# One weight load moved to the GpSimd queue, and gate and up matmuls of a MoE group interleaved over four PSUM banks

## The chip, the cores and the metric

The kernel runs on all eight NeuronCores of one Trainium2 chip, one batch element of 2048 tokens on each core. Every core runs the same program; no data goes between them. The cores form two dies of four (cores 0 to 3 and 4 to 7). The metric is device time in microseconds (us) of the slowest core.

## What is computed

Two layers over x of shape (8, 2048, 1024). Layer 0 adds causal attention and a mixture of experts (MoE) to the residual; layer 1 adds gated linear attention, a second MoE and a shared gated MLP. Both MoEs are dense: every expert works on every token, and the router's weight is zero for all but two experts of a token. The part that the change touches:

```python
# layer 0: E=8, D=1024, DFF=4096, t = 2048 tokens of a core
for e in range(E):
    h = silu(xt @ W1[e] + b1[e]) * (xt @ W2[e] + b2[e])
    y = y + (h @ W3[e] + b3[e]) * cw[:, e:e + 1]
# layer 1: E=8, D=1024, F=1408, the same without biases
g = silu(einsum('td,edf->etf', x, w_gate)) * einsum('td,edf->etf', x, w_up)
expert_out = einsum('etf,efd->etd', g, w_down)
```

## The kernel before

**The program and its order.** `Prog.emit` records instructions into one list for each engine; `build` writes them out in that order, each with its semaphore waits in front. A `Buf` holds the last write and the readers of a buffer, and waits are made from those. `p.dma(eng, ...)` (L106) puts a DMA issue into the list of the engine that is named: "sync" is the SP queue, "scalar" the queue of ScalarE (ACT), "gpsimd" that of GpSimd (POOL). So a DMA issue on "scalar" stands in line with ScalarE's activations: it is reached once everything before it in that list has been started, and its own waits are met. It doesn't wait for the activation ahead of it to end, only for it to be issued.

**mm_group** (L312) records a run of matmuls. The first one waits until all PSUM banks of the run are free. Each waits for its own operands. Only the last one raises TensorE's semaphore, and only it marks the banks as written and the operands as read: an engine that wants one of these banks waits for the whole run.

**moe** (L718) is called twice, for layer 0 (name f0, `dff` 4096) and layer 1 (name f1, `dff` 1408). For each of 8 experts and each of two chunks `ch` of 1024 tokens there is an up phase and a down phase.

*Up phase*: a loop over `nj` = 32 (layer 0) or 11 (layer 1) slices `j` of 128 hidden columns; I call the work of one j a group. A group loads two weight tiles of 128x1024 bf16, `wb1` (gate, W1) and `wb2` (up, W2), out of a ring of four pairs (`wbuf`). Its 32 matmuls of 128x512 are at L788, in four `mm_group`s of 8, one for each bank: gate tokens 0 to 511 (si=0), gate tokens 512 to 1023 (si=1), then up si=0 and up si=1. Even j use banks 0 to 3, odd j banks 4 to 7. Then for si=0 and si=1: a Silu by ScalarE into the scratch `hscr` (L804, in layer 1 L817), and a multiply by VectorE of `hscr` with the up bank into `h` (L809, in layer 1 L821). There is one `hscr`, so the second Silu waits for the first multiply.

*Where the weights come from*: in chunk 0 of layer 0, and in both chunks of layer 1, f32 weights are loaded by "gpsimd", cast to bf16 on the way. In layer 0 the "sync" queue also writes them back to the DRAM tensors `w1bf` and `w2bf`. In chunk 1 of layer 0 both tiles are read from these, both on "scalar". These two issues stand at the head of iteration j, so in ScalarE's list they follow the second Silu of group j-1.

*Down phase* (L862): two passes of 512 tokens over k = 0 to nj-1, eight banks, h times the W3 tile. It begins when all of `h` is written (one `Buf`). In layer 0 the W3 tiles come over "gpsimd" in the first pass of chunk 0 and from `w3bf` over "scalar" in the other three passes; in layer 1 the 11 tiles of an expert are loaded once, at j=2 of chunk 0. L876 adds the bias row of layer 0, L889 adds to the residual.

Layer 1's shared MLP (`swiglu`, L1218) has a loop of its own and isn't touched.

Of the kernel before, what the change touches and what calls it, by code (L numbers as in the profile page):

```python
# [19 lines left out]
DT = 8  # L20
# [187 lines left out]
def build_core_program(T, parts, dbg=None):  # L208
# [43 lines left out]
    with es:  # L252
# [23 lines left out]
        if "L0" in parts:  # L276
            xnT = ln_phase(c, layer=0)
            l0b = c.ar.alloc(2 * 8, "l0br")
            p.dma("sync", l0b.f32(0, 128, 0, 8), c.consts[:, 0:8], writes=[l0b.buf])
            rtile, rfini = router_prep(c, xnT, c.Wr, with_bias=True, sigma_scale=1.0,  # L280
                                       brap=l0b.f32(0, 128, 0, 8), brbuf=l0b.buf,
                                       bank_of=lambda t: 7)
            attn0(c, xnT, qi_hook=rtile)
            rfini()
            c.ar.freer(l0b)
            moe(c, xnT, dff=DFF0, wg=c.W1, wu=c.W2, wd=c.W3,
                router_w=None, sigma_scale=1.0, bias=True, name="f0")
            fold_bufs(xnT, xnT.tbufs)
            c.ar.freer(xnT)
# [22 lines left out]
def mm_group(c, bank_ids, mms, tail=None):  # L312
    p = c.p
    seq = list(mms) + list(tail or [])
    n = len(seq)
    banks = [c.BP[b] for b in bank_ids]
    for i, (fn, reads) in enumerate(seq):
        p.emit("tensor", fn, reads=reads,
               writes=(banks if i == n - 1 else []),
               war=(banks if i == 0 else ()),  # L320
               sem=(None if i < n - 1 else ""),
               first=(i == 0), last=(i == n - 1))
# [84 lines left out]
def xn_tiles(xnT, t0, t1):  # L407
    return xnT.tbufs[t0 // 128:(t1 + 127) // 128]
# [309 lines left out]
def moe(c, xnT, dff, wg, wu, wd, router_w, sigma_scale, bias, name):  # L718
    p, ar, T, TT = c.p, c.ar, c.T, c.TT
# [12 lines left out]
    nj = dff // 128  # L732
    CH = min(1024, T)
# [7 lines left out]
    nsub = max(CH // 512, 1)  # L741
    sub = CH // nsub
    for e in range(NE):
# [4 lines left out]
        for ch in range(nch):  # L748
            t0 = CH * ch
            for j in range(nj):  # L750
                if wd_res is not None and ch == 0 and j == 2:
                    for k in range(nj):
                        wsrc = bass.AP(wd.tensor, wd.offset + e * dff * D + 128 * k * D,
                                       [[D, 128], [1, D]])
                        c.p.dma("gpsimd", wd_res.bf(0, 128, 1024 * k, 1024 * (k + 1)),
                                wsrc, writes=[wd_res.buf], war=[wd_res.buf])
                wb1 = wbuf[(j % 4) * 2]
                wb2 = wbuf[(j % 4) * 2 + 1]
                src1 = bass.AP(wg.tensor, wg.offset + (e * nj + j) * 128 * D,
                               [[D, 128], [1, D]])  # L760
                src2 = bass.AP(wu.tensor, wu.offset + (e * nj + j) * 128 * D,
                               [[D, 128], [1, D]])
                if nch > 1 and dff == DFF0:
                    if ch == 0:
                        p.dma("gpsimd", wb1.bf(0, 128, 0, 1024), src1,
                              writes=[wb1.buf], war=[wb1.buf])
                        p.dma("sync", c.w1bf[e * nj + j], wb1.bf(0, 128, 0, 1024),
                              reads=[wb1.buf], writes=[c.Bw1bf[e * nj + j]])
                        p.dma("gpsimd", wb2.bf(0, 128, 0, 1024), src2,
                              writes=[wb2.buf], war=[wb2.buf])  # L770
                        p.dma("sync", c.w2bf[e * nj + j], wb2.bf(0, 128, 0, 1024),
                              reads=[wb2.buf], writes=[c.Bw2bf[e * nj + j]])
                    else:
                        p.dma("scalar", wb1.bf(0, 128, 0, 1024), c.w1bf[e * nj + j],
                              reads=[c.Bw1bf[e * nj + j]], writes=[wb1.buf], war=[wb1.buf])
                        p.dma("scalar", wb2.bf(0, 128, 0, 1024), c.w2bf[e * nj + j],
                              reads=[c.Bw2bf[e * nj + j]], writes=[wb2.buf], war=[wb2.buf])
                else:
                    p.dma("gpsimd", wb1.bf(0, 128, 0, 1024), src1,
                          writes=[wb1.buf], war=[wb1.buf])  # L780
                    p.dma("gpsimd", wb2.bf(0, 128, 0, 1024), src2,
                          writes=[wb2.buf], war=[wb2.buf])
                bk = 0 if (j % 2 == 0) else 4
                for mat, wb in ((0, wb1), (1, wb2)):
                    for si in range(nsub):
                        bank = bk + mat * nsub + si
                        mm_group(c, [bank],
                                 [(lambda t, d=d, t0=t0, si=si, wb=wb, bank=bank: t.matmul(  # L788
                                     c.P[bank][:, 0:sub],
                                     wb.bf(0, 128, 128 * d, 128 * (d + 1)),  # L790
                                     xnT.bf(0, 128, T * d + t0 + sub * si,
                                            T * d + t0 + sub * (si + 1)),
                                     start=(d == 0), stop=(d == DT - 1)),
                                   [wb.buf] + xn_tiles(xnT, t0 + sub * si,
                                                       t0 + sub * (si + 1)))
                                  for d in range(DT)])
                for si in range(nsub):
                    b1k = bk + si
                    b2k = bk + nsub + si
                    if bias:  # L800
                        b1ap = l0c.f32(0, 128, 8 + 32 * e + j, 9 + 32 * e + j)
                        b2ap = l0c.f32(0, 128, 264 + 32 * e + j, 265 + 32 * e + j)
                        p.emit("scalar", lambda s, b1k=b1k, b1ap=b1ap:
                               s.activation(hscr.f32(0, 128, 0, sub),  # L804
                                            c.P[b1k][:, 0:sub], AF.Silu,
                                            bias=b1ap, scale=1.0),
                               reads=[c.BP[b1k], l0c.buf], writes=[hscr.buf])
                        p.emit("vector", lambda v, j=j, si=si, b2k=b2k, b2ap=b2ap:
                               v.scalar_tensor_tensor(  # L809
                                   out=h.bf(0, 128, CH * j + sub * si,  # L810
                                            CH * j + sub * (si + 1)),
                                   in0=c.P[b2k][:, 0:sub], scalar=b2ap,
                                   in1=hscr.f32(0, 128, 0, sub),
                                   op0=ALU.add, op1=ALU.mult),
                               reads=[c.BP[b2k], hscr.buf, l0c.buf], writes=[h.buf])
                    else:
                        p.emit("scalar", lambda s, b1k=b1k: s.activation(  # L817
                            hscr.f32(0, 128, 0, sub), c.P[b1k][:, 0:sub],
                            AF.Silu, bias=0.0, scale=1.0),
                               reads=[c.BP[b1k]], writes=[hscr.buf])  # L820
                        p.emit("vector", lambda v, j=j, si=si, b2k=b2k: v.tensor_mul(  # L821
                            h.bf(0, 128, CH * j + sub * si, CH * j + sub * (si + 1)),
                            hscr.f32(0, 128, 0, sub), c.P[b2k][:, 0:sub]),
                               reads=[c.BP[b2k], hscr.buf], writes=[h.buf])
# [3 lines left out]
            for ps in range(npass):  # L828
                pt0 = t0 + PTOK * ps
                mms = {b: [] for b in range(2 * ntt)}  # L830
                first_use = (ch == 0 and ps == 0)
                for k in range(nj):
# [16 lines left out]
                    for tt4 in range(ntt):  # L849
                        for hf in range(2):  # L850
                            bank = tt4 * 2 + hf
# [3 lines left out]
                            else:  # L855
# [10 lines left out]
                                wap, start=(k == 0), stop=last_k),  # L866
# [5 lines left out]
                if bias:  # L872
                    for tt4 in range(ntt):
                        for hf in range(2):
                            bank = tt4 * 2 + hf
# [4 lines left out]
                                start=False, stop=True),  # L880
                                   reads=[c.ones.buf, b3row.buf],
                                   writes=[c.BP[bank]], first=False, last=True)
                for tt4 in range(ntt):
                    tglob = pt0 // 128 + tt4
                    cwap = c.cw.f32(0, 128, NE * tglob + e, NE * tglob + e + 1)
                    for hf in range(2):
                        bank = tt4 * 2 + hf
# [484 lines left out]
```

How the kernel before makes its waits and increments, by code:

```python
        def run(e_obj, eng):  # L120
            k = known[eng]
            for waits, fn, inc in self.recs[eng]:
                for (s, cnt) in waits:
                    if k.get(s, -1) < cnt:
                        e_obj.wait_ge(self.sems[s], cnt)
                        k[s] = cnt
                ins = fn(e_obj)
                if inc is not None:
                    s, amt = inc
                    ins.then_inc(self.sems[s], amt)
```

## Time and profile before

| what | value |
|---|---|
| time of the runs shown (2) | 11954.53 and 12609.84 us, median 12282.19 us |
| profiled execution | 12233.45 us |
| its span (first to last instruction, core 1) | 12231.9 us |
| spans of cores 0 to 3 | 12167.3 to 12231.9 us, granted TensorE clock 0.811 to 0.819 |
| spans of cores 4 to 7 | 11591.7 to 11660.6 us, granted TensorE clock 0.873 to 0.878 |

The profile is of core 1. Its span falls into layer 0's norm and attention (to 656 us), layer 0's MoE (656 to about 7520 us), layer 1's norm, gate and router (to 8037 us), layer 1's MoE (to about 10620 us), the shared MLP and the linear attention (to the end). PE is TensorE's matmuls, PEld its weight loads, DVE VectorE, ACT ScalarE, POOL GpSimd; a q behind the name is the engine's queue. The granted clock (PEclk) is the share of 2.4 GHz that TensorE was given in a stretch: 0.5 is the lower level, 1.2 GHz. Values between come from a mix, or from a limit on a whole die. Two executions of one program differ in how long each die spends under that limit; this is why a sum of this kind is made against the profiled execution's own time.

### The profile page before, as it was taken

The numbers are of one execution on the slowest core, as the hardware profiler recorded it, in microseconds if no ns is written. First come the engines' busy times: TensorE is split into PE (matmuls) and PEld (weight loads), VectorE is DVE, ScalarE is ACT, GpSimd is POOL, SyncE is SP. The second block draws the span as 40 slices with busy tenths as digits, with TensorE's granted clock in tenths as the row PEclk, the third lists the DMA queues.
The fourth block names the chain that finished last, engine by engine and source line by source line (L and its number), as shares of the span: only waits on it lengthen the run. The fifth ranks groups of instructions, "written<-read, shape, count | busy, mean of one in ns | idle before, by whom it ended". The sixth has DMA issues, their size and how long they took to land.

```text
span 12231.9 us, 133140 instructions; the slowest of 8 cores (11591.7 to 12231.9 us)
## 1 busy us (share of the span) xinstructions
PE 10031.4 (82%) x41720; PEld 4244.2 (35%) x41720; DVE 2286.5 (19%) x4339; ACT 1140.2 (9%) x1859; POOL 714.4 (6%) x1359
## 2 busy tenths in 40 slices
PE   5688898988988989989989986268888888997555
PEld 2443343433433433333333332123333333333222
DVE  2211111111111111111111112521111111112444
ACT  1210011101100110010010010000000000000000
POOL 0010010000100100100100100000000000000000
PEclk9899998999999999777887886567777777787565
DMA  2073471552743725614614612122223322233000
GB/s 49 1 139 90 107 154 57 138 130 67 149 105 90 161 67 125 132 52 116 133 55 115 135 54 71 31 44 44 44 48 48 48 43 45 33 68 85 9 9 33
DMA packets 515761, 954.89 MB, mean 78 GB/s; under 512 B 59776, under 2 KB 59792, under 8 KB 514960
## 3 DMA queue, kind: packets, MB, share of 16 engines
q0 software_dynamic: 192960, 350.89, 19.9%
q10 hardware_dynamic: 193824, 352.93, 9.6%
q1 hardware_dynamic: 128304, 242.55, 5.4%
q8 instruction: 367, 6.01, 0.2%
q14 instruction: 306, 2.51, 0.1%
HBM read 1073.08 MB, written 223.87 MB: 106 GB/s over the span
## 4 chain that ended last, share of the span: by engine, by line
PE 70%; DMA 15%; DVE 9%; issue 5%; ACT 1%; DVEq 0%; POOL 0%; POOLq 0%; SPq 0%; ACTq 0%
PE P L788 40%; PE P L862 18%; DMA arena<-w1bf 5%; PE P L1247 3%; DMA arena<-W 3%; DMA arena<-w_down 3%; DMA w3bf<-arena 2%; PE P L1013 2%; DVE arena L809 2%; PE P L1286 1%; PE P L1174 1%; DVE xres L889 1%; PE P L331 1%; PE P L614 1%; DVE arena L1090 1%
## 5 line engine op out<-in xcount | busy, mean ns | idle before, releaser
L788 PE MATMUL P<-arena 128*128 128x512 bf16 x22016 | 5550.0, 421 | 841.1 <-DMA arena<-w1bf 488.4
L788 PEld LDWEIGHTS P<-arena 128*128 128x128 bf16 x22016 | 2311.3, 106 | 4075.6 <-issue 2977.9
L862 PE MATMUL P<-arena 128*128 128x512 bf16 x11008 | 2795.6, 419 | 248.8 <-DMA arena<-W 150.7
L862 PEld LDWEIGHTS P<-arena 128*128 128x128 bf16 x11008 | 1146.5, 105 | 1896.9 <-issue 1344.0
L809 DVE SCALAR_TENSOR_TENSOR arena<-P,arena 128x512 bf16<-128x512 f32 x1024 | 768.9, 751 | 3771.0 <-PE P L788 3739.7
L804 ACT ACTIVATE arena<-P,arena 128x512 f32<-128x512 f32 x1024 | 703.6, 687 | 6017.9 <-PE P L788 3971.7
L889 DVE SCALAR_TENSOR_TENSOR xres<-P,arena,xres 128x512 f32<-128x512 f32 x512 | 366.7, 747 | 2855.5 <-PE P L876 2150.9
L331 PE MATMUL P<-arena 128*128 128x128 bf16 x904 | 109.1, 294 | 529.8 <-DVE arena L492 234.0
L114 POOL DMA_DIRECT2D arena<-W x768 | 405.6, 530 | 2173.1 <-PE P L788 1369.7
L821 DVE TENSOR_TENSOR arena<-arena,P 128x512 bf16<-128x512 f32 x352 | 242.3, 688 | 1474.1 <-PE P L788 1473.2
L817 ACT ACTIVATE arena<-P 128x512 f32<-128x512 f32 x352 | 210.2, 597 | 2313.2 <-PE P L788 1532.9
L1247 PE MATMUL P<-arena 128*128 128x512 bf16 x1408 | 372.2, 438 | 5.5 <-DMA arena<-sw_gate 5.5
L1013 PE MATMUL P<-arena 128*128 128x512 bf16 x768 | 253.1, 505 | 121.5 <-DVE arena L1037 76.6
L331 PEld LDWEIGHTS P<-arena 128*128 128x128 bf16 x904 | 82.0, 132 | 557.6 <-issue 557.6
L114 POOL DMA_DIRECT2D arena<-crow x9 | 4.5, 500 | 4140.5 <-PE P L876 3738.6
L1247 PEld LDWEIGHTS P<-arena 128*128 128x128 bf16 x1408 | 153.6, 109 | 223.9 <-issue 223.9
L1286 PE MATMUL P<-arena 128*128 128x512 bf16 x704 | 197.7, 446 | 19.5 <-DVE xres L1302 6.9
L1013 PEld LDWEIGHTS P<-arena 128*128 128x128 bf16 x768 | 90.5, 121 | 283.7 <-issue 281.4
L114 POOL DMA_DIRECT2D arena<-w_gate x176 | 94.2, 535 | 1104.1 <-PE P L788 1032.5
L917 PE MATMUL P<-arena 128*128 128x512 bf16 x256 | 73.3, 447 | 89.2 <-DMA arena<-Wgate 74.8
L555 PE MATMUL P<-arena 128*128 128x128 bf16 x1024 | 88.9, 258 | 55.6 <-ACT arena L561 36.0
L1080 PE MATMUL P<-arena 64*128 64x128 bf16 x256 | 45.6, 275 | 98.5 <-DVE arena L1090 68.8
(134 smaller groups left out, 2429.7 us busy)
## 6 DMA issues: line engine op xcount, KB each, us to landing
arena<-W POOLq DMA_DIRECT2D x768, 256.0 KB, 5.1
arena<-w3bf ACTq DMA_DIRECT2D x768, 256.0 KB, 2.6
w1bf<-arena SPq DMA_DIRECT2D x256, 256.0 KB, 4.3
w2bf<-arena SPq DMA_DIRECT2D x256, 256.0 KB, 4.2
w3bf<-arena SPq DMA_DIRECT2D x256, 256.0 KB, 4.3
arena<-w1bf ACTq DMA_DIRECT2D x256, 256.0 KB, 2.6
arena<-w2bf ACTq DMA_DIRECT2D x256, 256.0 KB, 2.8
arena<-w_gate POOLq DMA_DIRECT2D x176, 256.0 KB, 3.6
```

The costliest lines, as they stand in the source:

```text
L114: self.emit(eng, lambda e: e.dma_start(dst, src), reads=reads, writes=writes, war=war, sem=s, amt=16, extra_waits=waits)
L331: lambda t, dst=dst, src=src: t.transpose(dst, src, c.ident.bf(0, 128, 0, 128)),
L788: [(lambda t, d=d, t0=t0, si=si, wb=wb, bank=bank: t.matmul(c.P[bank][:, 0:sub], wb.bf(0, 128, 128 * d, 128 * (d + 1)), xnT.bf(0, 128, T * ...
L804: s.activation(hscr.f32(0, 128, 0, sub), c.P[b1k][:, 0:sub], AF.Silu, bias=b1ap, scale=1.0),
L809: v.scalar_tensor_tensor(out=h.bf(0, 128, CH * j + sub * si, CH * j + sub * (si + 1)), in0=c.P[b2k][:, 0:sub], scalar=b2ap, in1=hscr.f32(0 ...
L817: p.emit("scalar", lambda s, b1k=b1k: s.activation(hscr.f32(0, 128, 0, sub), c.P[b1k][:, 0:sub], AF.Silu, bias=0.0, scale=1.0), reads=[c.B ...
L821: p.emit("vector", lambda v, j=j, si=si, b2k=b2k: v.tensor_mul(h.bf(0, 128, CH * j + sub * si, CH * j + sub * (si + 1)), hscr.f32(0, 128, ...
L862: pt0=pt0, t0=t0, last_k=last_k: t.matmul(c.P[bank][:, 0:512], h.bf(0, 128, CH * k + (pt0 - t0) + 128 * tt4, CH * k + (pt0 - t0) + 128 * ( ...
L889: cwap=cwap: v.scalar_tensor_tensor(out=c.xres(tglob)[:, 512 * hf:512 * (hf + 1)], in0=c.P[bank][:, 0:512], scalar=cwap, in1=c.xres(tglob) ...
L1013: mms.append((lambda t, d=d, col=col, s3=s3, gi=gi: t.matmul(c.P[s3][:, 0:512], xncT.bf(0, 128, 1024 * gi + 128 * d, 1024 * gi + 128 * (d ...
L1247: [(lambda t, d=d, g0=g0, g1=g1, wb=wb, bank=bank: t.matmul(c.P[bank][:, 0:g1 - g0], wb.bf(0, 128, 128 * d, 128 * (d + 1)), xnT.bf(0, 128, ...
L1286: bank=bank, pt0=pt0: t.matmul(c.P[bank][:, 0:512], hreg.bf(0, 128, T * k + pt0 + 128 * tt4, T * k + pt0 + 128 * (tt4 + 1)), w3b.bf(0, 128 ...
```

## The change

Two edits in the up phase of `moe`.

1. In chunk 1 of layer 0 the load of `wb1` from `w1bf` is issued by "gpsimd" in place of "scalar". The load of `wb2` from `w2bf` stays on "scalar".
2. In both layers the four `mm_group`s of a group become one, over four banks. Its order is: for each of the 8 slices d of the contraction, gate si=0, gate si=1, up si=0, up si=1. The number and size of the matmuls stay.

```diff
                     else:
-                        p.dma("scalar", wb1.bf(0, 128, 0, 1024), c.w1bf[e * nj + j],
+                        p.dma("gpsimd", wb1.bf(0, 128, 0, 1024), c.w1bf[e * nj + j],
                               reads=[c.Bw1bf[e * nj + j]], writes=[wb1.buf], war=[wb1.buf])
                         p.dma("scalar", wb2.bf(0, 128, 0, 1024), c.w2bf[e * nj + j],
                               reads=[c.Bw2bf[e * nj + j]], writes=[wb2.buf], war=[wb2.buf])
...
-                for mat, wb in ((0, wb1), (1, wb2)):
-                    for si in range(nsub):
-                        bank = bk + mat * nsub + si
-                        mm_group(c, [bank],
-                                 [(lambda t, d=d, t0=t0, si=si, wb=wb, bank=bank: t.matmul(
...
-                                  for d in range(DT)])
+                banks = [bk + mat * nsub + si for mat in range(2) for si in range(nsub)]
+                mms = []
+                for d in range(DT):
+                    for mat, wb in ((0, wb1), (1, wb2)):
+                        for si in range(nsub):
+                            bank = bk + mat * nsub + si
+                            mms.append((lambda t, d=d, si=si, wb=wb, bank=bank, t0=t0:
+                                        t.matmul(
...
+                                start=(d == 0), stop=(d == DT - 1)),
+                                        [wb.buf] + xn_tiles(xnT, t0, t0 + CH)))
+                mm_group(c, banks, mms)
```

## Rows read from the trace of the kernel before

**Rows 1.** The page, part 1: busy time of TensorE, share of the span, instructions.
```profile
PE 10031.4 (82%) x41720; PEld 4244.2 (35%) x41720; DVE 2286.5 (19%) x4339; ACT 1140.2 (9%) x1859; POOL 714.4 (6%) x1359
```
**Rows 2.** Waits of TensorE's matmuls: engine, line, waited for, total us, times, longest.
```profile
PE P L788 <- DMA arena<-w1bf: 488.4, 248, 2.4
PE P L788 <- DMA arena<-w_gate: 294.6, 9, 35.1
```
**Rows 3.** Stretches of core 1: us, busy and count by engine, PEclk, DMA share, GB/s.
```profile
core 1: us, PE busy (x) PEld busy (x) DVE busy (x) ACT busy (x) POOL busy (x), PEclk, DMA share, GB/s
656.00:878.60 222.60, 222.60 (x1024) 100.34 (x1022) 47.30 (x63) 45.25 (x65) 31.66 (x60) 0.99 0.83 160
1027.70:1353.00 325.30, 259.71 (x1025) 106.11 (x1024) 51.79 (x70) 43.97 (x64) 0.00 (x0) 0.90 0.16 51
5214.00:5550.00 336.00, 281.54 (x1024) 110.51 (x1024) 51.67 (x70) 43.91 (x64) 0.00 (x0) 0.79 0.16 49
6622.00:6892.00 270.00, 270.00 (x1024) 111.36 (x1021) 47.31 (x63) 43.97 (x64) 31.66 (x60) 0.81 0.66 131
7054.00:7386.00 332.00, 278.56 (x1023) 109.73 (x1022) 51.27 (x69) 43.91 (x64) 0.00 (x0) 0.80 0.16 50
```
**Rows 4.** Chain that ended last, in time: one group of layer 0, chunk 1.
```profile
1036.76 7.04 PE P L788 x24
...
1043.96 0.76 DVE arena L809
...
1044.81 0.04 ACT arena L804
...
1044.88 2.62 DMA arena<-w1bf
1047.50 0.14 issue
```
**Rows 5.** Timeline of the same group: start, us, engine, line, operation, [idle before <-releaser].
```profile
1036.76 8.75 PE L788 MATMUL P<-arena 128*128 128x512 bf16 x32 [1.99 <-DMA arena<-w1bf]
1044.81 0.69 ACT L804 ACTIVATE arena<-P,arena 128x512 f32<-128x512 f32 x1 [4.78 <-DVE arena L809]
1044.88 0.33 ACTq L114 DMA_DIRECT2D arena<-w1bf  x1
1045.29 0.40 ACTq L114 DMA_DIRECT2D arena<-w2bf  x1
```
**Rows 6.** Timeline of PE, three groups later.
```profile
1069.30 7.07 PE L788 MATMUL P<-arena 128*128 128x512 bf16 x32 [2.10 <-DMA arena<-w1bf]
```
**Rows 7.** Timeline of layer 1's up phase: one ACT to DVE step.
```profile
8046.72 0.60 ACT L817 ACTIVATE arena<-P 128x512 f32<-128x512 f32 x1 [2.97 <-DVE arena L821]
8047.56 0.69 DVE L821 TENSOR_TENSOR arena<-arena,P 128x512 bf16<-128x512 f32 x1 [0.93 <-ACT arena L817]
```
**Rows 8.** Timeline of PE: down phases begin (layer 0 chunk 0, chunk 1, layer 1).
```profile
879.84 1.47 PE L862 MATMUL P<-arena 128*128 128x512 bf16 x6 [1.22 <-DVE arena L809]
...
1356.19 2.29 PE L862 MATMUL P<-arena 128*128 128x512 bf16 x5 [3.25 <-DMA arena<-w3bf]
...
8167.54 2.79 PE L862 MATMUL P<-arena 128*128 128x512 bf16 x10 [1.01 <-DVE arena L821]
```
**Rows 9.** Chain that ended last, in time: steps into a down phase.
```profile
878.84 0.76 DVE arena L809
879.60 0.24 issue
```
**Rows 10.** Stretches of core 1 with stalls of other kinds, columns as in rows 3.
```profile
200.00:600.00 400.00, 268.25 (x1977) 163.46 (x1976) 89.53 (x276) 87.57 (x223) 4.23 (x8) 0.82 0.04 6
...
11000.00:12000.00 1000.00, 642.98 (x3200) 286.20 (x3199) 349.62 (x1060) 29.55 (x50) 19.90 (x38) 0.63 0.13 32
```
**Rows 11.** The page, part 6: a weight load of chunk 0, size and us to landing.
```profile
arena<-W POOLq DMA_DIRECT2D x768, 256.0 KB, 5.1
```
**Rows 12.** Lines of PEld, weight loads of L788: busy us, mean ns, idle before.
```profile
L788 PEld LDWEIGHTS P<-arena 128*128 128x128 bf16 x22016 | 2311.3, 106 | 4075.6 <-issue 2977.9
```

More of the change, by code:

```diff
@@ L783, in moe @@
                 bk = 0 if (j % 2 == 0) else 4
-                for mat, wb in ((0, wb1), (1, wb2)):
-                    for si in range(nsub):
-                        bank = bk + mat * nsub + si
-                        mm_group(c, [bank],
-                                 [(lambda t, d=d, t0=t0, si=si, wb=wb, bank=bank: t.matmul(
[L789 to L795, printed above, removed]
-                                  for d in range(DT)])
+                banks = [bk + mat * nsub + si for mat in range(2) for si in range(nsub)]
[6 more added lines that the diff above has]
+                                        t.matmul(
+                                c.P[bank][:, 0:sub],
+                                wb.bf(0, 128, 128 * d, 128 * (d + 1)),
+                                xnT.bf(0, 128, T * d + t0 + sub * si,
+                                       T * d + t0 + sub * (si + 1)),
+                                start=(d == 0), stop=(d == DT - 1)),
+                                        [wb.buf] + xn_tiles(xnT, t0, t0 + CH)))
+                mm_group(c, banks, mms)
                 for si in range(nsub):
```

## The prediction

> **What bounds the kernel now.** I read the page first: TensorE is busy for 10031.4 us, 82% of the span, and every other engine for under a fifth of it [rows 1]. So time is lost or won only by what TensorE waits for, and by its clock. The waits of TensorE's matmuls come next. The largest is that of L788 for `arena<-w1bf`: 488.4 us in 248 waits, so 1.97 us each, and 248 is 31 groups in each of 8 experts [rows 2]. The second, 294.6 us in 9 waits, belongs to the starts of layer 1's experts, where 11 tiles of w_down are in front of the next gate tile on one queue. The change doesn't move those.
>
> The stretches show what the first wait costs in all. A chunk 0 of layer 0 (1024 matmuls, 32 groups) takes 222.6 us at a granted clock of 0.99, which is 6.96 us a group; the chunk 1 of the same expert takes 325.3 us at 0.90, which is 10.17 us a group [rows 3]. Of these 3.2 us the wait is 2.0. The other 1.1 to 1.2 is clock: after the stall some groups take 7.07 us and others 8.75 [rows 5, 6]. The chain of waits in chunk 1 gives the reason for the stall: the matmuls, the first multiply on VectorE (L809), the second Silu on ScalarE (L804), and 0.07 us after that Silu has started the issue of w1bf, which lands 2.62 us later [rows 4]. The load of group j+1 is held back by ScalarE's list, and not by a full ring of buffers. The DMA engines are 0.16 busy there [rows 3]. The load isn't late for lack of bandwidth.
>
> In the timeline of this group its 32 matmuls begin at 1036.76 and end at 1045.51. The second Silu has started at 1044.81 and w1bf is issued at 1044.88, 0.63 us *before* the group ends; w2bf goes out at 1045.29 [rows 5]. That order is possible because the up si=0 bank is complete a quarter of a group before the end.
>
> **Edit 1, w1bf on the GpSimd queue.** In chunk 1 POOL has nothing else to do (0.00 us busy [rows 3]); the w1bf load there waits only for its buffer, which group j-4 has used. So wb1 is there three groups ahead, and its wait of 2.0 us goes to nothing. Even if it took 5.1 us to land, as the casting loads of chunk 0 do [rows 11], over 20 us of matmuls cover it. ScalarE is rid of one issue, so w2bf is issued 0.41 us earlier relative to the Silu ahead of it (1045.29 against 1044.88 [rows 5]). But w2bf is still behind the second Silu of the group before. Until now it was needed only in the middle of a group, 16 matmuls late. The question is what edit 2 does to that.
>
> **Edit 2, one run over four banks.** Two things follow. First, wb2 is needed by the third matmul of a group in place of the seventeenth. Second, no bank is handed over before the group's last matmul. Silu, multiply, Silu, multiply then lie one behind another after the end E of a group:
>
> - E to first Silu 0.15 us (the last matmul before L809 ends at 1043.80, L809 starts at 1043.96 [rows 4]); Silu 0.69 [rows 5]; hand-over to VectorE 0.24 (8046.72 + 0.60 to 8047.56 [rows 7]); multiply 0.76, hand-over to ScalarE 0.09, issue of the DMA 0.07 [rows 4]: w2bf is issued at E + 2.00.
> - It lands 2.62 us later, and TensorE goes on after another 0.14 [rows 4]: at E + 4.76.
>
> What is late next is therefore w2bf, and later than w1bf is now. TensorE can do two matmuls of the next group (0.22 us each) and then stands for 4.3 us. The period without any loss of clock is 4.76 us and 30 matmuls of 7.07/32 us [rows 6], 6.63: 11.4 us, against 7.07 + 2.0 = 9.1 now.
>
> **The clock.** Now a group costs 10.17 where 9.1 would do: the 1.68 us between the 8.75 and the 7.07 us group [rows 5, 6] is paid in about 0.65 of the groups, after a stall of 2 us. No row shows a regular stall of 4.3 us, so I bound it. Below: no loss at all, 11.4 us. Above: the granted clock of 0.63 of a later stretch in which TensorE is busy 64% of the time [rows 10] gives 11.4/0.63 = 18.1 (the lost share of the clock times the period is what is added; for the present case 9.1 + 0.10 x 10.17 = 10.1, which fits). Between them, the attention's stretch, busy 67% at a clock of 0.82 [rows 10], gives 11.4/0.82 = 13.9. I take the loss as twice the present one, since the stall is twice as long: 2 x 0.65 x 1.68 = 2.2, so **13.6 us a group**.
>
> The Trainium skill ("TensorE: Matmul & The Clock Gate", section "HAM oscillation — how this bites in real kernels") says that a tile whose DMA wait is long against its own matmuls lets the array fall back to the low clock, and that every such tile then starts cold. By that rule each group pays at least one 1.68: 13.1 us or more, where the sum has 13.6. It speaks against this change; the trace agrees so far as two thirds of the groups pay today.
>
> **Chunk 1, the sum.** Five experts have a chunk 1 like the first, 10.17 us a group; the last three, at a granted clock near 0.8, take 336 and 332 us, so 10.4 [rows 3]. 31 groups x (5 x 3.43 + 3 x 3.2) = **+829 us**.
>
> **The ends of up phases.** The down phase wants all of h. In chunk 0 of layer 0 TensorE now waits 1.22 us [rows 8]. After the change it is 2.00 - 0.07 to the second Silu, 0.69, 0.24, multiply 0.76 and issue 0.24 [rows 9]: 3.86, +2.6. Before chunk 1's down phase the wait is for w3bf, issued behind the last Silu: from 0.64 before the end to 2.0 after, +2.6 on 3.25 [rows 8]. In layer 1 (Silu 0.60, multiply 0.69 [rows 7]) it is 3.5 against 1.01 [rows 8]: +2.5. 16 x 2.6 + 16 x 2.5 = **+82 us**, and for the clock after these longer gaps I take 1 us in 24 of the 32: **+24**. Nothing else is due to the handing over by fours: a bank set is used again one whole group later (6.96 us), and the four steps after E take 3.6.
>
> **At nothing.** In chunk 0 of layer 0 and in layer 1, wb1 and wb2 are both loaded ahead by POOL; wb1 is now released half a group later, 3.5 us, of some 20 us lead. At an expert's start, wb2 is wanted sooner than it lands: under 1 us, 8 times, **+6**. The weight loads are as many as before; at 106 ns each [rows 12] they hide under matmuls of 221 ns. If that cover were gone, chunk 0 could not run 1024 matmuls in 222.6 us [rows 3], so equal weights one behind another save nothing.
>
> **Sum**: 829 + 82 + 24 + 6 = 941. On the profiled execution, 12233.45 + 941 = **13174 us**. That execution is 49 us under the median of the two runs shown; they lie at 11954.5 and 12609.8, so on the faster one the sum would be 12896, on the slower 13551.
>
> **The rivals.**
>
> *The clock loses no more than now* (1.1 us a group). Period 12.5: 31 x (5 x 2.33 + 3 x 2.1) = 556, with the 82 and 6: 12878 us. For it: the fall of the clock may be the same one, only inside a longer stall. Against it: the groups that escape today would hardly do so after a stall twice as long.
>
> *Faster: w2bf is in time.* Then chunk 1 would run like chunk 0: 6.96 and, limited, 270/32 = 8.44 us a group [rows 3]. 31 x (5 x 3.2 + 3 x 2.0) = 682 less, plus 106 of the ends: 11657 us. Its place is the issue of w2bf, and it decides once that issue comes 2.5 us or more before E. By the chain it comes 2.0 after, and no other row puts it sooner: the second Silu's bank is handed over with the last matmul. It needs my reading of `mm_group` to be wrong.
>
> *The limited die recovers.* With TensorE idle more, dense stretches of the limited die might be granted 0.99 in place of 0.81, as chunk 0 of the first expert was against that of the seventh: 222.6 against 270 us [rows 3]. The spans of cores 4 to 7 are some 600 us shorter than core 1's. At most that much comes off: 12570 us, still slower. For it: the load falls. Against it: chunks at 0.8 with 2 us stalls have not lifted it so far. The same page of the Trainium skill (Part 1, the note on the peak-current limiter) says that dense matmuls on three or more cores of a die bring such a limit; all eight cores stay dense in chunk 0 and the down phases, so by that rule it stays.
>
> *The change doesn't do what it says*: w1bf stays late on POOL. Nothing in chunk 1 stands before it there, and w2bf would still set the pace. The time is the same 13174.
>
> **How the numbers follow.** The forecast 0.65; clock as now 0.17; the limited die recovers 0.12; w2bf in time 0.03; something that balances, within 2%, 0.03. A measurement of this kernel can tell about 2%, 245 us, from no change. Faster 0.03, same 0.03, slower 0.94. The range goes from 12600 (the recovered die, or the no-more-clock-loss rival on the faster of the two runs shown, 12600) to 13600 (the sum on the slower, and 15.3 us a group on the profiled one). The full bound of 18.1 us a group would give 14600 and is left out as under 1 in 10.
>
> **What the profile after would show.** L788's wait for w1bf gone, and in its place one for w2bf, 248 times, some 4.3 us each, about 1060 us. Chunk 1 of the first expert at about 430 us in place of 325.3, with a granted clock near 0.75 to 0.8. The first Silu of a group only after the group's 32nd matmul; w2bf issued 2.0 us after it. Down phases beginning 3.5 to 3.9 us behind the last L788. Chunk 0 at 223 us as before. I am wrong if w2bf is issued before the end of a group, if L788 in chunk 1 has no wait over 3 us, or if a group takes more than 16 us or less than 12.

## The result, and the profile after

The changed kernel takes 13271.72 us at the median (12540.41 to 13647.71, 11 runs), against 12266.22 (11703.55 to 12726.18, 10 runs) of the kernel before. The ratio in that first comparison was 1.036 [1.027, 1.046]. A later run of edit 2 alone gave 1.092 [1.085, 1.098]. A whole die can spend part of an execution at a granted clock of 0.81 where the other has 0.99, and in the first comparison even the best run of the kernel before, 11703.55, was by its length in part so limited (the same kernel reached 11473.34 later), while the best of the changed kernel, 12540.41, was not. The medians of that first comparison are 8.2% apart and the best executions 7.2%; which executions its 1.036 rests on can't be read off, because the core spans of the kernel before are not on record there.

So I compare dies that were not limited, called undisturbed below. The profiled execution of the changed kernel is one: 12544.79 us, cores from 12460.8 to 12543.2.

| undisturbed dies | cores span, us |
|---|---|
| before (13 dies in the runs beside order_only and changed_again, below) | 11398 to 11497 |
| changed (both dies of the profiled execution, 4 dies in changed_again) | 12461 to 12543 |

That is 1055 us or 9.2% between the middles of the two rows. The kernel is slower, and by more than the first ratio says.

The page of the changed kernel, part 1 (columns as in rows 1):

```profile
PE 9494.8 (76%) x41720; PEld 4120.6 (33%) x41720; DVE 2284.6 (18%) x4339; ACT 1143.3 (9%) x1859; POOL 852.1 (7%) x1615
```

TensorE's share went from 82% to 76% [rows 1]; its busy time is lower as well, since core 1 of the kernel before was limited for more than half of its span and this core was not. The waits of TensorE's matmuls after the change (L791 is L788 of before, L864 is L862):

```profile
PE P L791 <- DMA arena<-w2bf: 1132.4, 248, 5.5
PE P L791 <- DMA arena<-w_gate: 306.4, 9, 37.1
```

The wait for w1bf is gone and one for w2bf stands in its place, the same 248 times, 4.57 us each in place of 1.97 [rows 2]. The stretches of core 7, first expert, chunk 0 and chunk 1, and the last expert's chunk 1:

```profile
core 7: us, PE busy (x) PEld busy (x) DVE busy (x) ACT busy (x) POOL busy (x), PEclk, DMA share, GB/s
652.50:875.60 223.10, 222.69 (x1024) 100.20 (x1024) 46.53 (x62) 44.00 (x63) 31.67 (x60) 0.99 0.73 160
1035.80:1469.10 433.30, 291.01 (x1024) 113.23 (x1024) 49.03 (x66) 42.73 (x62) 15.02 (x28) 0.79 0.13 36
...
7667.80:8101.20 433.40, 292.94 (x1024) 113.72 (x1024) 49.05 (x66) 42.72 (x62) 15.03 (x28) 0.78 0.13 36
```

Chunk 0 is as before (222.6 us); chunk 1 takes 433.3 us where it took 325.3 [rows 3]: 13.54 us a group, at a granted clock of 0.79 in place of 0.90. One hand-over in the chain of the changed kernel shows why:

```profile
1182.72 0.70 ACT arena L806
...
1183.65 0.76 DVE arena L811
...
1184.49 0.04 ACT arena L806
...
1184.57 2.96 DMA arena<-w2bf
1187.52 0.14 issue
1187.65 8.71 PE P L791 x30
```

Silu (L806), multiply (L811), start of the second Silu, issue of w2bf, landing: now all of it lies behind the group. The timeline of PE has the other half of the step:

```profile
1187.65 9.12 PE L791 MATMUL P<-arena 128*128 128x512 bf16 x32 [4.66 <-DMA arena<-w2bf]
```

These 32 matmuls aren't one group. They are the 30 that waited and the first two of the next one, which need only the gate tile. The chain counts 30, and the 8.71 us of those 30 end at 1196.36, where the next Silu is released. The two that run ahead take the place of 0.43 us of the stall.

### The profile page after: what moved, and what is told of

It is laid out like the page before. It is cut to its first block, busy times and chain, and to the rows that moved or that the text cites. A ratio compares the mean times of both kernels' runs of the same rounds, so it can differ in the third digit from the quotient of the medians.

```text
span 12543.2 us, 127005 instructions; the slowest of 8 cores (12460.8 to 12543.2 us)
## 1 busy us (share of the span) xinstructions
PE 9494.8 (76%) x41720; PEld 4120.6 (33%) x41720; DVE 2284.6 (18%) x4339; ACT 1143.3 (9%) x1859; POOL 852.1 (7%) x1615
## 4 chain that ended last, share of the span: by engine, by line
PE 68%; DMA 15%; DVE 9%; issue 5%; ACT 2%; DVEq 0%; POOL 0%; POOLq 0%; ACTq 0%; SPq 0%
PE P L791 41%; PE P L864 16%; DMA arena<-w2bf 6%; DMA arena<-W 3%; DMA arena<-w_down 3%; PE P L1249 2%; DMA w3bf<-arena 2%; PE P L1015 2%; DVE arena L811 2%; ACT arena L806 2%; DVE xres L891 1%; PE P L1288 1%; PE P L331 1%; PE P L1176 1%; PE P L614 1%
## 5 line engine op out<-in xcount | busy, mean ns | idle before, releaser
L791 PE MATMUL P<-arena 128*128 128x512 bf16 x22016 | 5369.2, 410 | 1551.4 <-DMA arena<-w2bf 1132.4
L791 PEld LDWEIGHTS P<-arena 128*128 128x128 bf16 x22016 | 2267.6, 104 | 4652.2 <-issue 2450.7
L864 PE MATMUL P<-arena 128*128 128x512 bf16 x11008 | 2596.3, 396 | 365.1 <-DMA arena<-W 177.0
L864 PEld LDWEIGHTS P<-arena 128*128 128x128 bf16 x11008 | 1102.7, 101 | 1857.7 <-issue 711.8
L811 DVE SCALAR_TENSOR_TENSOR arena<-P,arena 128x512 bf16<-128x512 f32 x1024 | 768.3, 750 | 4545.8 <-ACT arena L806 4525.4
L806 ACT ACTIVATE arena<-P,arena 128x512 f32<-128x512 f32 x1024 | 706.0, 689 | 6734.9 <-PE P L791 6172.4
L114 POOL DMA_DIRECT2D arena<-w1bf x256 | 137.4, 539 | 3498.4 <-PE P L791 3480.3
L1015 PE MATMUL P<-arena 128*128 128x512 bf16 x768 | 223.1, 458 | 121.1 <-DVE arena L1039 76.6
L1249 PE MATMUL P<-arena 128*128 128x512 bf16 x1408 | 307.0, 381 | 5.4 <-DMA arena<-sw_gate 5.4
L331 PEld LDWEIGHTS P<-arena 128*128 128x128 bf16 x904 | 80.9, 130 | 557.2 <-issue 557.2
L1249 PEld LDWEIGHTS P<-arena 128*128 128x128 bf16 x1408 | 138.3, 98 | 173.9 <-issue 9.7
L1288 PE MATMUL P<-arena 128*128 128x512 bf16 x704 | 168.2, 394 | 30.1 <-DMA arena<-sw_down 10.3
L1015 PEld LDWEIGHTS P<-arena 128*128 128x128 bf16 x768 | 83.5, 112 | 260.5 <-issue 206.3
L919 PE MATMUL P<-arena 128*128 128x512 bf16 x256 | 63.6, 401 | 97.8 <-DMA arena<-Wgate 74.5
```

What stands on the lines that cost most here:

```text
L114: self.emit(eng, lambda e: e.dma_start(dst, src), reads=reads, writes=writes, war=war, sem=s, amt=16, extra_waits=waits)
L331: lambda t, dst=dst, src=src: t.transpose(dst, src, c.ident.bf(0, 128, 0, 128)),
L791: t.matmul(c.P[bank][:, 0:sub], wb.bf(0, 128, 128 * d, 128 * (d + 1)), xnT.bf(0, 128, T * d + t0 + sub * si, T * d + t0 + sub * (si + 1)), ...
L806: s.activation(hscr.f32(0, 128, 0, sub), c.P[b1k][:, 0:sub], AF.Silu, bias=b1ap, scale=1.0),
L811: v.scalar_tensor_tensor(out=h.bf(0, 128, CH * j + sub * si, CH * j + sub * (si + 1)), in0=c.P[b2k][:, 0:sub], scalar=b2ap, in1=hscr.f32(0 ...
L864: pt0=pt0, t0=t0, last_k=last_k: t.matmul(c.P[bank][:, 0:512], h.bf(0, 128, CH * k + (pt0 - t0) + 128 * tt4, CH * k + (pt0 - t0) + 128 * ( ...
```

## The experiments

### order_only: edit 2 without edit 1

```diff
-                        p.dma("gpsimd", wb1.bf(0, 128, 0, 1024), c.w1bf[e * nj + j],
+                        p.dma("scalar", wb1.bf(0, 128, 0, 1024), c.w1bf[e * nj + j],
```
(against the changed kernel)

> Edit 2 alone: the four runs of a group become one over four banks; w1bf and w2bf both stay on the scalar queue, as in the kernel before. Theory A (the late hand-over of the banks puts ScalarE's second Silu, and with it every load behind it, 2.0 us after the group's end): w1bf is issued at E + 2.0 and TensorE waits 4.5 us or more for it, 248 times; a group of chunk 1 takes 13.5 to 13.9 us, a chunk 1 some 435 us, cores of an undisturbed die span 12500 to 12600 us, as the changed kernel. Rival B (moving w1bf to the GpSimd queue is what makes the load late, through contention of two queues or a slow software DMA): chunk 1 stays near 325 us and the span on an undisturbed die near 11450 us plus 80 us for the ends of up phases.

Measured: ratio to the kernel before 1.092 [1.085, 1.098], median 12581.64 us of 5 runs; undisturbed cores 12456 to 12580 us. Its timeline in chunk 1, core 0:

```profile
1193.48 0.69 ACT L806 ACTIVATE arena<-P,arena 128x512 f32<-128x512 f32 x1 [11.28 <-PE P L791]
...
1195.32 0.33 ACTq L114 DMA_DIRECT2D arena<-w1bf  x1
1195.73 0.40 ACTq L114 DMA_DIRECT2D arena<-w2bf  x1
...
1198.01 8.26 PE L791 MATMUL P<-arena 128*128 128x512 bf16 x29 [4.68 <-DMA arena<-w1bf]
```

and the stretch of its first chunk 1:

```profile
1059.50:1493.70 434.20, 285.08 (x1024) 108.69 (x1024) 49.09 (x66) 42.61 (x62) 0.00 (x0) 0.86 0.12 38
```

Theory A holds and B falls: w1bf is issued 1.84 us after the first Silu begins, as w2bf is in the changed kernel (1.85), and the chunk takes 434.2 us. Edit 2 alone does all the harm. Beside it edit 1 neither helps nor hurts by the spans (12456 to 12580 us without it, 12461 to 12543 with it); the likely reason is that the gate tile that it brings in time is used for two matmuls before the missing up tile stops TensorE.

### queue_only: edit 1 without edit 2

```diff
-                        p.dma("scalar", wb1.bf(0, 128, 0, 1024), c.w1bf[e * nj + j],
+                        p.dma("gpsimd", wb1.bf(0, 128, 0, 1024), c.w1bf[e * nj + j],
```
(against the kernel before)

> Edit 1 alone: w1bf on the GpSimd queue, w2bf on the scalar queue, four runs of a group as in the kernel before. Theory A: w1bf is there early, and w2bf, issued 0.7 us before a group's end and landing 2.6 us later, is needed only by the seventeenth matmul, 3.5 us in: no wait in chunk 1, which takes about 223 us as chunk 0 does, at a granted clock of 0.98 or more. On an undisturbed die this is 790 us less than before, about 10650 us. Rival B: chunk 1 is slower than 325 us. Rival C (the time that the chip gives is set by the limit on a die and not by these waits: a denser kernel is throttled more): undisturbed cores are as theory A says, but most executions show a die at a granted clock near 0.8, and the median falls by less than half of the 790 us.

Measured: lowest 10669.77 us, all eight cores 10595.3 to 10668.2; six runs with a median of 11563.02, beside 11632.87 (7 runs) of the kernel before. Its chunks 0 and 1 of the first expert, core 5:

```profile
654.80:877.70 222.90, 222.84 (x1024) 100.54 (x1024) 47.33 (x63) 45.40 (x65) 31.66 (x60) 0.99 0.83 160
1026.80:1247.90 221.10, 221.10 (x1025) 100.06 (x1024) 51.76 (x70) 44.08 (x64) 15.02 (x28) 1.00 0.25 71
```

Chunk 1 has no idle time left and runs at the full clock, 104 us less than before. On undisturbed dies edit 1 alone is worth about 800 us, as theory A said. In its timeline w2bf is still issued behind the second Silu, but that is inside the group:

```profile
1102.20 0.69 ACT L804 ACTIVATE arena<-P,arena 128x512 f32<-128x512 f32 x1 [3.63 <-DVE arena L809]
1102.27 0.33 ACTq L114 DMA_DIRECT2D arena<-w2bf  x1
```

C holds too as far as it goes: in five of the six runs one die or both were at a mean clock of 0.78 to 0.89, and the median fell by 70 us only; but so had one die or both in four of the seven of the kernel before. Six runs against seven don't tell whether a denser kernel meets the limit more often, or these runs did by chance.

### both_pool: the interleaved order with neither load behind a Silu

```diff
-                        p.dma("scalar", wb2.bf(0, 128, 0, 1024), c.w2bf[e * nj + j],
+                        p.dma("gpsimd", wb2.bf(0, 128, 0, 1024), c.w2bf[e * nj + j],
```
(against the changed kernel)

> Both edits, and w2bf on the GpSimd queue too: the interleaved group with no load behind a Silu. Theory A: nothing in chunk 1 waits any more, a group takes 7.0 us, chunk 1 about 225 us. What stays of edit 2 is its price at the ends of the up phases: the down phase begins 3.6 to 3.9 us after the last up matmul in place of 1.2 (layer 0) and 1.0 (layer 1), 80 to 110 us in all. Undisturbed span about 10750 us. Rival D (the interleaving itself slows TensorE, by its bank changes or weight loads): chunks 0 and 1 take over 235 us.

Measured: undisturbed cores 10786.5 to 10879.2 us. Core 0, chunk 1 of the first expert:

```profile
1028.00:1251.70 223.70, 223.66 (x1024) 100.70 (x1024) 49.11 (x66) 42.62 (x62) 29.78 (x56) 0.99 0.20 66
```

D falls: the interleaved order itself runs at the speed of chunk 0. What stays, against queue_only, is about 200 us between the middles of the undisturbed cores (10833 and 10630), more than the 80 to 110 expected. Its down phases begin late, 3.79 and 4.75 us after the last up matmul in the first expert, as the changed kernel's do (shown below).

Cores 0 to 3 are undisturbed in the profiled executions of both, so their phases can be set side by side, from the first to the last matmul of each, summed over the kernel and averaged over the four cores. The difference of the spans is 194 us: 80 us are the later starts of the down phases, 50 the later starts of the up phases behind a down phase, 49 the down phases themselves and 20 the up phases of layer 0; the rest cancels to within 5. The down phases take longer at the same number of matmuls because the matmuls are slower. Core 0 of queue_only, then of both_pool:

```profile
L862 PE MATMUL P<-arena 128*128 128x512 bf16 x11008 | 2530.4, 389 | 280.0 <-DMA arena<-W 168.2
...
L864 PE MATMUL P<-arena 128*128 128x512 bf16 x11008 | 2580.0, 395 | 367.4 <-DMA arena<-W 176.9
```

### two_scratch: one link out of the chain

```diff
-    hscr = ar.alloc(2 * 512, name + "_hscr")
+    hscrs = [ar.alloc(2 * 512, f"{name}_hscr{i}") for i in range(2)]
...
                 for si in range(nsub):
+                    hscr = hscrs[si % 2]
```
(against the changed kernel)

> The changed kernel with two scratch tiles for the Silus, one for each si, so that the second Silu doesn't wait for the first multiply. Theory A: the second Silu starts at about E + 0.9 and w2bf is issued at E + 0.95, 1.05 us sooner; the stall of L791 is 3.3 to 3.5 us in place of 4.6, and a group of chunk 1 takes 10.8 to 12.5 us in place of 13.5 (1.05 us of stall and a part of the clock loss). Chunk 1 350 to 400 us. Rival E (the wait is the DMA's own, whatever ScalarE does): the stall stays over 4.4 us.

Measured: best run 11641.06 us, 899 under the changed kernel's best in the first comparison, with all eight cores undisturbed (11563.9 to 11639.5 us). The timeline of a group in its first chunk 1, core 2:

```profile
1190.55 0.69 ACT L807 ACTIVATE arena<-P,arena 128x512 f32<-128x512 f32 x1 [8.82 <-PE P L791]
1190.76 0.33 ACTq L114 DMA_DIRECT2D arena<-w2bf  x1
...
1193.43 7.07 PE L791 MATMUL P<-arena 128*128 128x512 bf16 x31 [2.61 <-DMA arena<-w2bf]
```

The waits for w2bf, and the stretch of that chunk:

```profile
PE P L791 <- DMA arena<-w2bf: 677.0, 248, 4.0
...
1037.40:1365.10 327.70, 241.62 (x1003) 101.90 (x1024) 49.08 (x66) 39.20 (x62) 15.02 (x28) 0.94 0.15 48
```

The chain is what sets the stall (E falls), but I had its new length wrong: w2bf is issued 0.21 us after the *first* Silu starts, ahead of the second one's start, so it goes out 1.64 us sooner and not 1.05. A DMA issue in ScalarE's list is thus not held by a Silu ahead of it that has its operands and only waits for the engine; in the changed kernel it was held because that Silu waited for a semaphore. And the period fell to 10.24 us a group, under the range I gave. The stall fell by 1.84 us on average (677.0/248 = 2.73 in place of 4.57) and the period by 3.30. The rest is faster matmuls: TensorE is busy for 241.62 us of this chunk in place of 291.01, at a granted clock of 0.94 in place of 0.79.

### ahead: same queue, another place in the list

```diff
                 mm_group(c, banks, mms)
+                if nch > 1 and dff == DFF0 and ch > 0 and j + 1 < nj:
+                    load_bf(e, j + 1)
                 for si in range(nsub):
```
(against the changed kernel; `load_bf` issues w1bf and w2bf, both on "scalar", and their old place is left to j = 0)

> Interleaved order as in the changed kernel, both w1bf and w2bf on the scalar queue, but the two loads of group j+1 are written ahead of group j's Silus in ScalarE's list. Theory A (it is the place in the list that makes the load late, not which queue carries it): they are issued some 2 us after the end of group j-1, 5 us before they are needed; no stall in chunk 1, which takes 223 to 226 us; undisturbed span 10750 to 10870 us, as with both loads on the GpSimd queue. Rival G (the scalar queue itself cannot carry both loads in time beside the Silus): a wait for w1bf or w2bf of over 1 us in most groups stays.

Measured: lowest 10854.06 us, undisturbed cores 10782.8 to 10852.5. TensorE has no wait for w1bf or w2bf among its longer ones, and an undisturbed chunk 1 (core 1) is

```profile
5438.60:5662.60 224.00, 223.94 (x1024) 100.77 (x1024) 49.14 (x66) 42.61 (x62) 0.00 (x0) 0.99 0.23 71
```

G falls: the scalar queue carries both loads in time. What makes them late is their place behind the Silus.

### changed_again: the size, once more

No edit.

> The changed kernel once more, unaltered, against the kernel before on one chip. Theory A (the change costs some 1080 us on a die at full clock, and the ratio of 1.036 of the first comparison had dies of the kernel before under a limit in its faster runs): undisturbed cores of the changed kernel span 12450 to 12550 us, of the kernel before 11400 to 11540, ratio 1.085 to 1.10. Rival F (the ratio of 1.036 is the change's true size, and part of the 1080 us is given back elsewhere): a ratio under 1.05 again.

Measured: median 13730.6 us (12539.65 to 13886.12, 6 runs), beside 12331.32 (11635.03 to 12696.48, 7 runs). The cores of the profiled execution:

```profile
core 3: 12532.7 us, clock 0.862
core 4: 13528.5 us, clock 0.774
```

Undisturbed cores span 12462 to 12538 us, those of the kernel before beside it 11404 to 11497: A holds, 9.2% again. Too few of its runs are undisturbed on both dies for a ratio with an interval, so the size rests on the spans of dies and on order_only. Two stretches of the limited die, core 4, chunk 1 and chunk 0:

```profile
7081.90:7546.00 464.10, 321.19 (x1003) 120.58 (x1022) 48.87 (x66) 42.63 (x62) 15.05 (x28) 0.70 0.12 34
7700.50:7970.80 270.30, 268.11 (x1003) 111.27 (x1022) 46.53 (x62) 42.63 (x62) 31.77 (x60) 0.81 0.57 131
```

On a limited die a group of chunk 1 takes 14.5 us, not 13.5, and TensorE's idle time has not lifted the limit.

### spread_wdown: a version that beats both

Edit 1 alone, and the second wait of [rows 2] attacked: the loads of w_down stand one by one behind those of wb1 and wb2.

```diff
-                if wd_res is not None and ch == 0 and j == 2:
-                    for k in range(nj):
...
+                if wd_res is not None and ch == 0 and j >= 2:
+                    for k in (range(j - 2, nj) if j == nj - 1 else (j - 2,)):
...
```
(against the kernel before; the new lines stand behind the loads of wb1 and wb2, and edit 1 isn't shown again)

> Edit 1 alone, and in layer 1 the 11 loads of w_down one at a time behind the weight loads of j = 2 to 10 (three at the last) in place of all at j = 2. Theory: the wait of L788 for w_gate, 322 us in 9 waits, falls to the one at the layer's start, about 40 us at most, and chunk 0 of layer 1 goes from 117 to about 77 us for each expert; undisturbed span 10660 - 8 x 38 = 10350 us. Rival H (the down phase then waits for the last three w_down tiles): L862 gets a wait of 5 us or more at each chunk 0 of layer 1, and less than 200 us are won. On dies under a limit the time is several hundred us higher, as with edit 1 alone.

Measured: lowest 10358.55 us, all cores 10323.0 to 10356.4; median of six runs 11251.39, beside 12331.32 (7 runs) of the kernel before. The wait for w_gate is 25.2 us, once, in place of 322.4 us in 9 waits (queue_only), and L862 has no wait for w_down: H falls. Between the middles of undisturbed cores (10312 to 10363 us) this is 1110 us or 9.7% under the kernel before.

## Why the prediction was right and where it was wrong

**What was late next: right.** With E the end of a group's last matmul, the issue of w2bf was forecast at E + 2.00. In the changed kernel the end of the group is at 1182.57 (0.15 us before the Silu at 1182.72), and the issue at 1184.57 is at E + 2.00. It landed 2.96 us later and not 2.62, so TensorE went on at E + 5.08 where I had 4.76. In order_only w1bf took at most 2.55 (issue 1195.32, TensorE at 1198.01, less 0.14), though w2bf went out 0.41 us behind it, and in two_scratch w2bf took at most 2.53, with w1bf 0.23 us behind it. In the changed kernel w1bf goes out 1.40 us ahead of w2bf. So the 0.4 us more may be those of a load that shares the DMA engines with an earlier one; this wasn't tested by itself.

**The period: right, by two errors that cancel.** Forecast 13.6 us a group, measured 13.54. Without a loss of clock it would be 5.08 + 6.63 = 11.7 (I had 11.4), so the clock cost 1.8 us (I had 2.2). The rival with 1.1 us falls. That the two errors cancelled is luck. And my reason, twice the stall, twice the loss, doesn't hold. I set the runs side by side for the first chunk 1, the loss being the period less the stall and 7.07 us of matmuls; a slow group is one of the 31 behind a stall whose 32 matmuls take over 8.3 us in place of 7.07 (the last one, of 30, over 7.7):

| kernel | stall (idle in the timeline) | period | granted clock | clock loss | slow groups |
|---|---|---|---|---|---|
| before | 2.0 us | 10.17 | 0.90 | 1.1 | 20 |
| two_scratch | 2.6 to 3.0 us | 10.24 | 0.94 | 0.2 to 0.6 | 10 |
| changed | 4.66 us | 13.54 | 0.79 | 1.8 | 31 |
| order_only | 4.68 us | 13.57 | 0.86 | 1.8 | 31 |

The longer stall of two_scratch costs less clock than the shorter one of the kernel before. I had let 0.65 of the groups pay 1.68 us twice; in the changed kernel every group pays about once (no 32 matmuls take under 8.75 us). The mean granted clock of a stretch doesn't give the loss either: it is 0.86 in order_only and 0.79 in the changed kernel at the same period. The rule of the Trainium skill that I weighed ("TensorE: Matmul & The Clock Gate", section "HAM oscillation — how this bites in real kernels") came out for the changed kernel, where the trace agrees: every group is slow, and the 30 matmuls shown took 8.71 us where 6.63 would do. What decides at stalls of 2 to 3 us, where 20 and 10 of 31 groups are slow, stays open.

**The ends of up phases: right in kind, too small.** The down phases of the changed kernel begin (layer 0 chunk 0, chunk 1, layer 1; before: [rows 8]):

```profile
879.42 1.01 PE L864 MATMUL P<-arena 128*128 128x512 bf16 x2 [3.79 <-DVE arena L811]
...
1473.74 2.72 PE L864 MATMUL P<-arena 128*128 128x512 bf16 x6 [4.65 <-DMA arena<-w3bf]
...
8979.78 3.63 PE L864 MATMUL P<-arena 128*128 128x512 bf16 x11 [3.37 <-DVE arena L823]
```

Forecast 3.9, 5.9 and 3.5. The middle one was too long because w3bf landed 2.57 us after its issue, where it had taken 3.75 before. In all 32 places this part is 80 us (both_pool against queue_only), where I had 82. What I missed is behind them. The stretches of one whole expert of each layer, core 5 of the kernel before, in its undisturbed part:

```profile
4133.80:4957.40 823.60, 726.55 (x3104) 311.54 (x3105) 119.03 (x160) 88.23 (x128) 51.23 (x98) 0.94 0.47 113
9037.30:9310.10 272.80, 233.44 (x1058) 103.76 (x1057) 53.20 (x77) 26.31 (x44) 29.02 (x55) 0.94 0.34 54
```

The same of core 7 of the changed kernel:

```profile
4441.20:5391.20 950.00, 764.50 (x3105) 319.35 (x3106) 118.96 (x160) 88.27 (x128) 68.37 (x129) 0.88 0.40 98
9894.10:10187.10 293.00, 241.27 (x1057) 105.30 (x1058) 53.17 (x77) 26.31 (x44) 29.09 (x55) 0.91 0.30 50
```

In this pair an expert of layer 0 takes 126 us more, of which 108 are chunk 1, so 18 are left; one of layer 1 takes 20 more. I had 7 and 7 for these (2 x 2.6 or 2.5, and 1 to 2 of clock). The pair overstates it, because experts and cores differ: averaged over the undisturbed experts and cores in the traces it is 13 a layer 0 expert beside chunk 1, and 10 a layer 1 expert (277.7 us in queue_only, whose layer 1 is that of the kernel before, and 288 in the changed kernel). Eight times both is 184 us, which fits the total span: 1055 less 8 x 108 is some 190 us, where I had 112.

One missing term is in my sentence "Nothing else is due to the handing over by fours". A group that is one run starts only when all four of its banks are free, and the first group after a down phase now waits for the residual adds in them:

```profile
PE P L791 <- DVE xres L891: 45.6, 23, 2.3
```

The kernel before has no such wait at L788, since its first run wants one bank only. The other missing term is the clock: the matmuls of the down phases take some 50 us more and those of layer 0's up phases up to 20 (both_pool against queue_only), where I had 24. Each of the two is some 45 us more than I had.

**The base of the sum: the step that failed.** The forecast was 12233.45 + 941 = 13174, 7.7% more, where the first comparison gave 3.6%. The added time was not too large: on undisturbed dies it is 1055 us, 114 more than my sum, 35 of them in chunk 1 (864 for 829) and 79 in the rest. But I added it to one execution of the kernel before, in which die 0 was limited from about 4900 us on, and took the result for what two kernels would show side by side. The spread of the limit is as large as the change: the kernel before spans 11398 us on an undisturbed core and 12700 on its slowest limited one, the changed kernel 12449 and 13902, over all executions on record. The ratio then depends on which executions meet it. The profile held the means to say so: its two dies differed by 0.06 in mean clock and 600 us in span. I should have taken the undisturbed stages of both dies as the base (11.4 ms): with the same 941 us that gives 12388 us for an undisturbed execution, where the middle of the measured cores is 12502. The limit's share should have been a range of its own. What the ratio of 1.036 itself is made of stays open, as said above. The measured median, 13271.72, is 98 us over the forecast, but that is luck: it rests on executions that were limited. The profiled one, 12544.79, and the two best of the eleven lie under the range's low end of 12600. The upper bound of 18.1 us a group was also read in a stretch of the limited die ([rows 10], core 1 after 4900 us), and by the sum's own terms it gives about 14290 us and not 14600; neither moved the forecast.

**The rivals.** The faster case needed w2bf to be issued before the group's end; it is issued 2.00 us after. That the limited die recovers is not borne out: the changed kernel's limited die is at 0.77 in changed_again and chunk 0 there takes 270.3 us, as before [rows 3]. The reason that I gave against this rival, dense matmuls on three or more cores of a die, doesn't decide it either: in queue_only all eight cores run the denser kernel with a mean clock of 0.909 to 0.914, and an up phase of 1024 matmuls takes 221 to 224 us on average on each.

## What to carry to other kernels

A load that stands behind compute in an engine's list goes out only once that compute has met its waits. So when you move the point at which a result is handed over, follow every DMA issue that stands behind its reader. A run of matmuls over several banks also starts only when all of them are free. Freeing one of two loads brings nothing if the same change makes the other one needed sooner. Before a sum is made, look at the granted clock of all dies in the same stage, and use the undisturbed one as the base.

## What was not expected of the hardware

- ScalarE's queue issues a DMA while an activation ahead of it still waits its turn: 0.21 us after the start of the first Silu, with the second not begun (two_scratch). The section on the kernel before says that everything ahead must have been started; this run shows that it need not.
- 1.84 us less stall brought 3.30 us a group (two_scratch), the rest because only 10 of 31 groups are slow in place of all. A stall of 2.0 us, in the kernel before, leaves 20 of 31 slow. No run here says why.
- All eight cores can get through an execution unlimited (queue_only, 10595 to 10668 us on all cores; core 5 has its dense chunks at 0.99 and 1.00), and in another one die of the same program is at 0.78 on average and takes 1500 us longer (12170.7 against 10669.8). No property of the kernel that I varied settled which it is.
